# Hybrid block on one core: attention's last unit and the second expert front in another order

### What does this kernel compute?

```python
def _L0_ffn_ref(hidden_states, gate_w, shared_gate_w, shared_up_w, shared_down_w, routed_gate_w, routed_up_w, routed_down_w):
    x = hidden_states.reshape(-1, h)
    shared_out = _swiglu(x, shared_gate_w, shared_up_w, shared_down_w)
    logits = x @ gate_w
    topk_ids = jnp.argmax(logits, axis=-1)
    topk_val = jnp.max(logits, axis=-1)
    scores = jax.nn.sigmoid(topk_val)[:, None]
    xs = x * scores
    tokens_per_expert = jnp.zeros((E,), jnp.int32).at[topk_ids].add(1)
    order = jnp.argsort(topk_ids)
    sorted_x = xs[order]
    ...
    return (shared_out + routed_out).reshape(b, s, h)

# second attention: multi-level block attention, 16 heads of 64
out = Ysum / (Asum + EPS)[..., None]
out = out @ w_out.T + b_out

x = x + attn_a(layernorm(x))
x = x + ffn(layernorm(x))
x = x + attn_b(layernorm(x))
x = x + ffn(layernorm(x))
```

### What was edited?

At attention's end, the slots of the first half (first_slots) go from behind the last unit's division to before it, behind the division of the unit before. The second half of the last normalising multiply goes from GpSimd to VectorE (normalise_late). In the second expert front, the row numbers of the first half go behind the norm of chunk 3; chunks 2 and 3 are routed one by one, each from a bank of its own, with the logits of chunk 2 before the turn of chunk 3; the first shared output comes behind the count and its add behind the second half's row numbers; the slots' experts (split off second_places) come last; one shared_half goes before the count, the two keep_clock matmuls are dropped, and shared_out of chunk 1 goes ahead of the slot row. The first expert layer (k == 0) keeps its order.

```diff
--- before.py
+++ after.py
@@ -49,7 +49,7 @@
 RUNS = SLOTS * SLOT_ROWS // P
 FIRST_RUNS = (TOK // BATCH // SLOT_ROWS + EXPERTS) * SLOT_ROWS // P
 FOUND = 4
-SLOT_BOUND = "second_places keeps the expert of a slot between 0 and EXPERTS - 1"
+SLOT_BOUND = "slot_experts keeps the expert of a slot between 0 and EXPERTS - 1"
 ROW = C + 1
 ROUNDER = 1.5 * 2.0 ** 28
 HALF_TILES = TILES // 2
@@ -953,8 +953,7 @@
         def logits_bank(k, c, chunks=1):
             if k == 1 and c < EARLY:
                 return ring("logits", c, 0)[:, 0:CT * EXPERTS]
-            at = c % 2 * CT * EXPERTS if k == 1 else 0
-            return (bank[0] if k == 1 else rows_bank(k, c))[:, at:at + chunks * CT * EXPERTS]
+            return rows_bank(k, c)[:, 0:chunks * CT * EXPERTS]
 
         def half_of(k, part):
             return f_half1 if part else f_half0 if k == 0 else f_half_early
@@ -1110,11 +1109,10 @@
             chain(dve.tensor_tensor(a.over, by(a.upto)[:, :, HALF_TILES - 1], a.slots, ALU.subtract))
             chain(dve.tensor_tensor(a.first, a.taken, a.slots, ALU.subtract))
 
-        def first_rows(dve, chain, k):
+        def first_places(dve, chain, k):
             a = half_of(k, 0)
             chain(dve.tensor_tensor(a.place, a.upto, a.rank, ALU.add))
             chain(dve.tensor_tensor(by(a.place), by(a.place), spread(a.first), ALU.add))
-            row_numbers(dve, chain, a, 0)
 
         def second_places(dve, chain, k):
             before, a = half_of(k, 0), half_of(k, 1)
@@ -1132,6 +1130,9 @@
             chain(dve.tensor_tensor(a.place, a.place, a.upto, ALU.add))
             chain(dve.tensor_tensor(by(a.place), by(a.place), spread(before.taken), ALU.add))
             row_numbers(dve, chain, a, 1)
+
+        def slot_experts(dve, chain, k):
+            before, a = half_of(k, 0), half_of(k, 1)
             chain(dve.tensor_scalar(before.cmp[:, 0:EXPERTS], before.taken, place_col[:, 1:2], None, ALU.is_le))
             chain(dve.reduce_sum(before.cmp[:, EXPERTS:], before.cmp[:, 0:EXPERTS], AX))
             chain(dve.scalar_tensor_tensor(before.cmp[:, EXPERTS:], before.cmp[:, EXPERTS - 1:EXPERTS], -float(EXPERTS), before.cmp[:, EXPERTS:],
@@ -1203,18 +1204,25 @@
                 shared_out(pe, k, 0)
             else:
                 front_turn(pe, k, 2)
+                front_logits(pe, k, 2)
                 front_turn(pe, k, 3)
-                front_logits(pe, k, 2)
                 front_logits(pe, k, 3)
+                shared_half(pe, k, 1, 0, 1)
+            count_tokens(pe, k, 1)
+            if k == 0:
+                shared_half(pe, k, 1, 0, 1)
+            else:
                 shared_out(pe, k, 0)
-            count_tokens(pe, k, 1)
-            shared_half(pe, k, 1, 0, 1)
             shared_half(pe, k, 1, 1, 2)
-            keep_clock(2)
+            if k == 0:
+                keep_clock(2)
             shared_half(pe, k, 2, 0)
+            if k == 1:
+                shared_out(pe, k, 1)
             done(pe, "slot_col", 1)
             pe.matmul(bank[7][0:1, 0:P], f_slot_col, ident, start=True, stop=True).then_inc(t["slot_row"], 1)
-            shared_out(pe, k, 1)
+            if k == 0:
+                shared_out(pe, k, 1)
             shared_half(pe, k, 2, 1, 3)
             shared_half(pe, k, 3, 0, 5)
             shared_out(pe, k, 2)
@@ -1353,10 +1361,11 @@
 
             if k == 0:
                 front_statistics(dve, chain, 3)
-                first_rows(dve, chain, k)
+                first_places(dve, chain, k)
+                row_numbers(dve, chain, half_of(k, 0), 0)
             else:
                 row_ids(dve, k)
-                first_rows(dve, chain, k)
+                first_places(dve, chain, k)
             c = STEPS - 1
             dve.wait_ge(ln_rstd, LN_F[k] + STEPS)
             for i in range(CT):
@@ -1364,18 +1373,26 @@
                                         f_stats[c][:, 2 * i:2 * i + 1], f_rstd[c][:, i:i + 1], ALU.subtract, ALU.mult)
             ins.then_inc(t["xn_last"], 1)
             if k == 1:
+                row_numbers(dve, chain, half_of(k, 0), 0)
+                product_shared(dve, k, 0, 0)
+                route(dve, chain, k, 2, 1)
+                route(dve, chain, k, 3, 1)
+                product_shared(dve, k, 0, 1)
+                second_places(dve, chain, k)
+                add_shared(dve, k, 0)
                 for n in range(2):
-                    product_shared(dve, k, 0, n)
-                route(dve, chain, k, 2, 2)
+                    product_shared(dve, k, 1, n)
+                slot_experts(dve, chain, k)
             else:
                 route(dve, chain, k, 2, 1)
                 for n in range(2):
                     product_shared(dve, k, 0, n)
                 route(dve, chain, k, 3, 1)
-            add_shared(dve, k, 0)
-            second_places(dve, chain, k)
-            for n in range(2):
-                product_shared(dve, k, 1, n)
+                add_shared(dve, k, 0)
+                second_places(dve, chain, k)
+                slot_experts(dve, chain, k)
+                for n in range(2):
+                    product_shared(dve, k, 1, n)
             done(dve, "slot_row", 1)
             chain(dve.tensor_scalar(f_slot_row[0:1, :], bank[7][0:1, 0:SLOTS], float(WROW), None, ALU.mult))
             dve.tensor_copy(f_slot_at[0:1, :].rearrange("o (j s) -> o s j", j=SIDE), f_slot_row[0:1, :].rearrange("o (s j) -> o s j", j=SIDE)).then_inc(t["rows"], 1)
@@ -1591,7 +1608,7 @@
 
         h = {n: sem("b_" + n) for n in (
             "shift xn xt x pooled packed packed_odd ready coarse proj drained scored subbed turned expd weighed merged summed y_out z_out divided normed o biased "
-            "acc logits_in").split()}
+            "acc logits_in normed_late").split()}
         w_in, wo_in, bias_in = [sem(f"b_w_in{r}") for r in range(2)], [sem(f"b_wo_in{r}") for r in range(2)], sem("b_bias_in")
 
         UNITS = BATCH * PAIRS
@@ -1815,7 +1832,10 @@
                 pe.wait_ge(wo_in[n % 2], 16 * (n // 2) + 16)
                 for i in range(SEQ // P):
                     if i % 4 == 0:
-                        pe.wait_ge(h["normed"], 2 * n + i // 4 + 1)
+                        if n == LAST and i:
+                            pe.wait_ge(h["normed_late"], 1)
+                        else:
+                            pe.wait_ge(h["normed"], 2 * n + i // 4 + 1)
                         if n < LAST:
                             bank_free("out", n, i // 4)
                     mm = pe.matmul(ring("out", n, i // 4)[:, i % 4 * C:i % 4 * C + C], b_yn[:, i * P:i * P + P],
@@ -2042,6 +2062,12 @@
                        .then_inc(h["divided"], 1)
                 dve.wait_ge(h["divided"], 2 * n + 2)
 
+            def normalise_late():
+                part = slice(CHUNK, SEQ)
+                dve.wait_ge(h["y_out"], UNITS)
+                dve.wait_ge(h["o"], 2 * LAST)
+                dve.tensor_tensor(b_yn[:, part], b_y[:, part], b_rec[:, part], ALU.mult).then_inc(h["normed_late"], 1)
+
             def gather_out(n, j):
                 dve.wait_ge(h["biased"], n // PAIRS + 1)
                 dve.wait_ge(h["o"], 2 * n + j + 1)
@@ -2097,8 +2123,10 @@
                     divide(n - 1)
                 if n == PAIRS + 6:
                     front_inverse(dve, chain, 1)
+                if n == LAST:
+                    first_slots(dve, chain, 1)
                 if n == UNITS:
-                    first_slots(dve, chain, 1)
+                    normalise_late()
                 if n < LAST:
                     soften(n, ROUGH)
                 if n == 0:
@@ -2193,7 +2221,7 @@
                     pool.wait_ge(h["merged"], MERGES * (n + 1))
                     pack(1)
                 pool.wait_ge(h["y_out"], n + 1)
-                for j in range(2):
+                for j in range(2 if n < LAST else 1):
                     part = slice(j * CHUNK, j * CHUNK + CHUNK)
                     pool.wait_ge(h["divided"], 2 * n + j + 1)
                     after(pool, h["o"], 2 * (n - 1) + j + 1)
```

### Where does the old version spend its time?

How to read it: one execution, slowest core, us unless ns; L and a number is a source line. 1 busy time by engine, 2 the same in 40 slices (tenths; PEclk the granted TensorE clock), 3 DMA queues, 4 the chain that set the end, 5 groups by cost and what they waited for, 6 DMA issues and landing times.

```text
span 559.1 us, 16575 instructions
## 1 busy us (share of the span) xinstructions
PE 506.0 (91%) x6408; PEld 307.2 (55%) x6408; DVE 425.8 (76%) x979; ACT 291.5 (52%) x624; POOL 250.6 (45%) x294
## 2 busy tenths in 40 slices
PE   6989888888989998999999999999999967989991
PEld 3323232356544544777767777777777755644540
DVE  3396958988747766878899888899878988847762
ACT  3644254254458864666545555546644523448870
POOL 3556677655524454252244443233333335533542
PEclk9999899998999998999999999999999987899997
DMA  6899820000269962100000000000000000169964
GB/s 182 319 426 270 94 25 0 2 0 20 66 194 277 273 211 67 31 3 21 21 21 22 22 21 22 22 21 22 22 20 9 7 2 9 40 184 277 277 215 137
DMA packets 45325, 54.09 MB, mean 97 GB/s; under 512 B 10880, under 2 KB 36416, under 8 KB 44224
## 3 DMA queue, kind: packets, MB, share of 16 engines
q1 hardware_dynamic: 42688, 47.78, 29.6%
q0 software_dynamic: 2560, 5.26, 2.7%
HBM read 43.55 MB, written 9.48 MB: 95 GB/s over the span
## 4 chain that ended last, share of the span: by engine, by line
PE 63%; DVE 22%; issue 6%; DMA 3%; ACT 3%; POOL 2%; SPq 0%; DVEq 0%; POOLq 0%; ACTq 0%
PE psum L1249 9%; PE psum L1748 7%; PE psum L1730 7%; PE psum L1821 5%; PE psum L1800 5%; PE psum L1268 4%; PE psum L1769 3%; PE psum L1256 3%; DVE arena L761 3%; POOL sorted_x L1467 2%; DVE arena L755 2%; PE psum L277 2%; PE psum L278 2%; PE psum L1007 1%; DVE arena L2030 1%
## 5 line engine op out<-in xcount | busy, mean ns | idle before, releaser
L2200 POOL TENSOR_TENSOR arena<-arena 128x512 f32<-128x512 f32 x32 | 40.9, 1302 | 110.6 <-issue 103.9
L1495 POOL DMA_INDIRECT y_tok<-arena,to x48 | 46.6, 971 | 63.3 <-ACT arena L1318 62.1
L1916 ACT ACTIVATE arena<-psum 128x512 f32<-128x512 f32 x64 | 38.1, 597 | 47.4 <-PE psum L1730 44.4
L1730 PE MATMUL psum<-arena 128*128 128x512 f32 x128 | 59.2, 605 | 0.7 <-ACT arena L1899 0.7
L1249 PE MATMUL psum<-experts,arena 128*32 x96 | 50.2, 604 | 1.1 <-ACT arena L1308 1.1
L1249 PE MATMUL psum<-arena 128*32 128x512 f32 x288 | 50.9, 605 | 0.0
L661 POOL TENSOR_TENSOR arena<-arena 128x512 f32<-128x512 f32 x32 | 37.2, 1179 | 27.9 <-DVE arena L761 17.5
L1748 PE MATMUL psum<-arena 128*128 128x128 f32 x384 | 47.5, 278 | 0.8 <-ACT arena L1921 0.8
L1748 PEld LDWEIGHTS psum<-arena 128*128 128x128 f32 x384 | 45.2, 192 | 1.8 <-ACT arena L1921 1.8
L2137 POOL TENSOR_TENSOR arena<-arena 128x256 f32<-128x256 f32 (+4 forms) x75 | 33.6, 447 | 25.9 <-ACT arena L1935 18.9
L1730 PEld LDWEIGHTS psum<-arena 128*128 128x128 f32 x128 | 22.9, 189 | 35.4 <-issue 33.8
(11 more groups left out here) (240 smaller groups left out, 1195.2 us busy)
## 6 DMA issues: line engine op xcount, KB each, us to landing
arena<-in_experts SPq DMA_DIRECT2D x48, 384.0 KB, 4.4
experts<-in_experts SPq DMA_DIRECT2D x8, 1536.0 KB, 17.3
arena<-sorted_x SPq DMA_DIRECT2D x48, 64.5 KB, 3.7
sorted_x<-zeros SPq DMA_DIRECT2D x2, 1536.0 KB, 14.3
arena<-in_w_qkv SPq DMA_DIRECT2D x16, 192.0 KB, 2.8
arena<-y_tok SPq DMA_DIRECT2D x8, 256.0 KB, 3.1
x_tok<-in_x SPq DMA_DIRECT2D x4, 256.0 KB, 4.6
arena<-in_w_out SPq DMA_DIRECT2D x16, 64.0 KB, 1.9
```

The costliest lines, as they stand in the source:

```text
L1495: pool.indirect_dma_start(out=y_tok, out_offset=bass.IndirectOffsetOnAxis(ap=f_to[:, s:s + 1], axis=0), in_=f_gy[(s + 4) % 8], in_offset=N ...
L1730: pe.matmul(ring("in", n, j)[:, :], b_w[n % 2][:, which * P:which * P + P], x, start=True, stop=True)\
L1916: act.activation((b_q, b_k)[which][:, part * CHUNK:part * CHUNK + CHUNK], src, ACT.Copy, scale=(D_B ** -0.5, 1.0)[which]).then_inc(h["drai ...
L2200: pool.tensor_tensor(b_yn[:, part], b_y[:, part], b_rec[:, part], ALU.mult).then_inc(h["normed"], 1)
```

### How fast was the old version?

| what | value |
|---|---|
| time, median of 3 | 561.95 us |
| all three | 561.98, 559.59, 561.95 us |
| span of the profiled execution | 559.1 us |
| that execution's own time | not recorded apart from the three above |
| granted TensorE clock, mean | 0.969 |
| busy share PE / DVE / ACT / POOL | 91% / 76% / 52% / 45% |
| chain that ended last | PE 63%, DVE 22%, issue 6%, DMA 3%, ACT 3%, POOL 2% |

### What happened to the run time?

The kernel now needs 0.54% more time.

The changed kernel takes 564.16 us (median of 8, 562.62 to 564.82) against 561.38 us for the kernel before (8 runs on the same chips). The ratio is 1.0054, 95% interval [1.0035, 1.0072]: slower by 3.0 us, and outside the range of the prediction.

The account below looks back on a forecast made before the run. It took the kernel as bound by serial VectorE work with TensorE hand-overs, then GpSimd's last eight scatters. Attention's end at 0 and a front gain of about 1.0 us were summed to -0.9 us: 561.1 us, range 559.2 to 562.7.

Parts of the forecast that it names:

- Taking the slots' experts off the line ahead of the shared outputs: Second expert front: slot_experts and the keep_clock matmuls leave TensorE's line, helping it reach gathered rows about 0.9 us sooner.
- The row numbers come 1.0 us sooner: Second expert front: chunks routed one by one bring row numbers 0.4 to 1.9 us sooner, gain about 1.0 us.
- Attention's end is neutral: Attention's end: slots moved into VectorE's wait and the multiply taken over sum to 0, between -0.8 and +1.0 us.
- the add that was to come where it had been: Attention's end: the first residual add after the last division comes at about 464.3 us, where it was.
- The slots overflowed VectorE's wait: Attention's end: slots moved into VectorE's 1.62 us wait overflow it by an estimated 1.4 us, beside GpSimd's multiplies.
- VectorE's half of the multiply cost it nothing: Attention's end: the multiply that VectorE takes over costs it nothing; TensorE can start half a multiply after the division.
- The first rows are met 0.9 us sooner by TensorE: Second expert layer: despite later shared outputs, TensorE reaches the first gathered rows about 0.9 us sooner.
- The strongest other way: TensorE's idle at attention's end drops the clock through the count: gains lost, 1.5 us added, 563.5 us; slower given 0.05.

### Why was the prediction wrong?

The prediction said 561.1 us (559.2 to 562.7), 0.9 us under the 561.95 us that the kernel before had in three runs; it came to 564.16 us, slower by 0.54% [0.35%, 0.72%].

**The main cause is the place of the slots' experts.** The slots' experts are the list that says which expert's weights each slot of sorted rows needs. The change computes it last, behind the add and the products of the shared outputs, and TensorE makes the slot row (the same list, turned) behind a shared_out. By the slot row the sync engine starts four expert loads of 384 KB. With this one part undone the ratio to before fell from 1.0054 [1.0035, 1.0072] to 1.0021 [0.9994, 1.0049]; with attention's end as before in both, it fell from 1.0049 [1.0027, 1.0070] to 1.0000 [0.9980, 1.0020]. That is 1.9 and 2.8 us of the 3.0 us lost; the second pair's intervals lie apart, the first pair's overlap a little. The mean of the two is 2.3 us, give or take an estimated 1.2 us (from the four intervals, taken as independent).

**How it costs.** The loads started 5.56 us behind the row numbers (by which GpSimd scatters the second half's rows) instead of 3.84. They fill the DMA engines (share 0.84 in 491 to 493 us and 0.96 in 493 to 495), and the last scatter does not land before they are through: the share is 0.74 in 496 to 497 us and 0.00 in the next, and the fetches start at 497.77. All traces together; all but the last kernel have four loads ahead of the fetches:

| kernel | loads start ahead of last scatter | last scatter to fetch | loads to fetch |
|---|---|---|---|
| before | 5.84 us | 2.58 us | 8.42 us |
| attention's end alone changed | 5.86 | 2.94 | 8.80 |
| front alone changed | 5.41 | 3.39 | 8.80 |
| changed, slots' experts early | 5.40 | 3.28 | 8.68 |
| changed | 4.14 | 4.06 | 8.20 |
| changed, attention's end back | 4.14 | 4.04 | 8.18 |
| changed, one more matmul in TensorE's last wait | 4.15 | 4.65 | 8.80 |
| changed, two loads only | 4.13 | 2.32 | 6.45 |

The fetches start 8.2 to 8.8 us behind the loads, whatever the scatters do; with half the bytes it is 6.45 us, and the scatter lands in 2.3 us at the same late slot row. That last kernel shows the wait on the loads, but it won little time (ratio 1.0038 [1.0010, 1.0065]), as TensorE then waited 2.41 us for the third load. The Trainium skill, DMA: Bandwidth & Descriptors, Queues, rings and completion order, states that each DMA engine goes round the queues that it has work for, packet by packet, and that a semaphore's increment lands only after every earlier write of that engine, in all its queues. These traces agree: the scatters are on another queue than the loads, and their landing still moved with the loads by 2.3 us (2.32 to 4.65). Which of the two rules did it they can't tell.

**What followed.** TensorE had finished its shared work and waited 1.34 us for the first rows (1.39 us in the execution with attention's end back). In the changed kernel's profiled execution its granted clock then fell to 0.50 for some 3 us, and the way from the second turned rows to the fourth took 4.55 us instead of 3.26. That fall came in two of the three profiled executions with the late slot row and four loads, and in none of the four with it early (before, the front alone, attention's end alone, the slots' experts early again); in how many of the timed runs it came is open. With one more matmul of 0.9 us ahead of the first rows the scatter landed later still, TensorE waited 1.29 us behind that matmul, and the clock fell too; so what the wait has to do with the fall is not shown.

**The profiled pair, stage by stage.** Times are counted from a common mark just ahead of the change, the start of the transpose of sums of the last but one attention unit. To the end of the program it takes 106.3 us before and 110.3 us after. Of these 4.0 us, 1.3 are lost up to the second half's row numbers, 1.5 from there to the fetches, and 1.3 at the first experts, in the fall of the clock. The first 1.3 us are not the change's for certain: the same code reached the row numbers 31.45 to 33.49 us behind the mark in four executions.

Step by step:

- *Taking the slots' experts off the line ahead of the shared outputs, and two clock-keeping matmuls, frees VectorE and TensorE, and nothing waits for the slots' experts (no term was put down for it).* This is the step that failed: a term put at nothing without a reason, which measured 1.9 us in one comparison and 2.8 in the other. The work is 1.3 us on VectorE, but the loads stand behind it, and the fetches behind the loads.
- *The row numbers come 1.0 us sooner, and so do scatters and rows.* Not borne out. From the last unit's add to the row numbers it took 20.56 us instead of 20.70 in the profiled pair, since VectorE waited 1.35 us for chunk 3's logits and 0.44 us for counts that stood behind a shared_half at granted clock 0.50. With the front alone changed it was 20.56 us too, and the time 1.0000 [0.9980, 1.0020] of before. Where the clock was still up at chunk 3's logits the same front took 19.39 to 19.63 us, but the front before took 19.67 us in one such execution as well; a gain or a loss of up to 1.1 us is not ruled out. And a sooner scatter doesn't bring sooner rows where the loads are in the way.
- *Attention's end is neutral, between -0.8 and +1.0 us.* Alone it took 1.0007 [0.9988, 1.0025] of the time before, +0.4 us: inside the bounds, though the interval reaches to +1.4. The parts were mis-sized, and the add that was to come where it had been came 1.46 us later. The slots overflowed VectorE's wait by 1.86 us where 1.4 was given (last transpose at 6.63 us instead of 4.77). VectorE's half of the multiply cost it nothing, as was said: it took 1.31 us, and VectorE waited 1.76 us more behind it. That wait was for TensorE, whose last 16 matmuls ran at clock 0.50 (3.41 us). In the one execution with attention's end changed where the clock was still up at their start, they took 2.65 us, and the add came 12.06 us behind the mark instead of 12.93, only 0.6 us later than before. VectorE had most of the delay back by the row numbers when the front was as before (0.47 us left).
- *The first rows are met 0.9 us sooner by TensorE.* Its shared work was done 34.79 us behind the last unit's add instead of 35.10, so 0.3 us sooner, and then it waited.
- *The strongest other way, a fall of the clock at attention's end that stays through the count and adds 1.5 us.* Its first half came: the last projection ran wholly at clock 0.50, where before only its second half did (2.08 us for eight matmuls, the first eight 1.13). But the clock was back at 1.00 from 465 us to 471, and attention's end alone cost 0.4 us of time. It didn't carry the loss.

Two things stay open. The one is the size that the traces give to the main cause. From the mark to the end the eight traces stand in the order of their times, and moving the slots' experts early takes 2.1 us and, with attention's end as before, 3.1 us off. But 1.2 and 2.2 us of that lie ahead of the row numbers, where each pair has the same code. Behind the row numbers, to the end of the program, it is 0.9 us in both (76.8 us to 75.9, and 75.6 to 74.8), against 74.1 us before. So the times give more than the traces can assign to the wait on the loads, and how often the clock falls in them wasn't measured; the changed kernel's profiled execution was the fastest of its eight. The other is attention's end: its three comparisons (0.0005, 0.0021 and 0.0007 of the time slower with it) are each smaller than their uncertainty.

### What carries over to other kernels?

Ask of each small result what transfers it starts, not only which engine waits for it: here 1.3 us of VectorE work on an expert list stood ahead of 1.5 MB of loads, and those ahead of the landing that set the next stage. Where small scatters and large loads share the DMA engines, the last scatter lands when the loads are through, so the loads must start early; putting two of the four behind the fetches freed the scatter here, but the third load then came 2.41 us too late. A piece moved into another engine's wait fits only by its duration beside what else runs there, and a stage gained by reordering has to be read against the whole list of what TensorE has in front of the count. And where the same code reaches the same point up to 2.0 us apart from one execution to the next, one pair of traces shows an order and a wait, but does not price 1 us.

### What did the runs show of the hardware?

- A scatter of 128 rows landed 2.4 to 2.9 us behind its issue (medians) in the stretch 470 to 486 us, where no expert loads ran.
- A scatter of 128 rows that needs 2.3 us from issue to landing with half the loads needed 4.0 to 4.65 us when 1.5 MB of loads had started only 4.1 us ahead of it.
- A VectorE operation on 32 columns that takes 0.18 to 0.20 us took 1.08 us while GpSimd ran 128x512 multiplies, and ended 0.04 us behind the second of them (456.16 and 456.12 us). A 128x512 multiply on VectorE beside one of 1.26 us on GpSimd took 1.31 us and ended 0.55 us behind it (461.69 and 461.14 us); with other traces 1.34 beside 1.28 us, 0.55 us behind too.
- With nearly the same wait of TensorE ahead of the first rows (1.34 and 1.39 us) the granted clock fell to 0.50 within 3 us in one execution and stayed at 1.00 in another.
